# Self attention on tiles: 16 reciprocals on VectorE, spread over the heads' columns by GpSimd, blocks re-sorted

**Profiler page.** One profiled execution on the slowest core, in us unless ns is written; L12 is line 12 of the kernel. 1 busy time (PEld: TensorE's weight loads), 2 busy tenths in 40 slices (PEclk: granted clock), 3 DMA queues, 4 the chain that ended last, 5 costly groups with the idle time before them and its releaser, 6 DMA issues.

```text
span 1557.9 us, 38097 instructions
## 1 busy us (share of the span) xinstructions
PE 1383.9 (89%) x11646; PEld 1027.4 (66%) x11647; DVE 939.2 (60%) x2446; ACT 735.4 (47%) x2345; POOL 386.6 (25%) x900
## 2 busy tenths in 40 slices
PE   6999999985999387888869998999999998998999
PEld 4767766764999265566645666777767776676666
DVE  5889999963322488888760028888878786122300
ACT  4666666642443164455542216666666665211121
POOL 0112221220000655555410012434334332101000
PEclk9999999986999698888989999999999999999899
DMA  3111111243221100000400000000000000000000
GB/s 100 45 50 49 46 46 49 69 139 116 72 71 61 31 20 12 12 12 12 154 1 5 1 5 12 12 6 10 5 10 10 5 5 1 1 1 0 9 15 24
DMA packets 42771, 50.62 MB, mean 32 GB/s; under 512 B 4704, under 2 KB 36176, under 8 KB 42576
## 3 DMA queue, kind: packets, MB, share of 16 engines
q1 hardware_dynamic: 39056, 41.89, 8.7%
q0 software_dynamic: 3072, 7.34, 1.6%
q10 hardware_dynamic: 576, 0.52, 0.1%
HBM read 37.69 MB, written 12.06 MB: 32 GB/s over the span
## 4 chain that ended last, share of the span: by engine, by line
issue 37%; PE 35%; POOL 17%; DVE 8%; DMA 1%; POOLq 1%; SPq 1%; DVEq 0%; ACT 0%; ACTq 0%
PE psum L1396 7%; PE psum L1375 7%; PE psum L937 4%; PE psum L915 4%; PE psum L373 3%; PE psum L342 2%; DVE nmax L349 2%; POOL work L1021 2%; POOL junk L226 2%; DVE work L388 2%; PE psum L420 2%; POOL arena L1053 1%; POOL arena L1061 1%; POOL arena L1064 1%; PE psum L432 1%
## 5 line engine op out<-in xcount | busy, mean ns | idle before, releaser
L358 ACT ACTIVATE wa<-psum,nmax 112x375 f32<-112x375 f32 x512 | 286.7, 572 | 194.8 <-DVE nmax L349 176.7
L349 DVE TENSOR_REDUCE nmax<-psum 112x2 f32<-112x750 f32 x256 | 227.5, 930 | 42.0 <-PE psum L342 40.2
L373 PE MATMUL psum<-const,wa 112*125 112x112 f32 x1536 | 246.3, 284 | 3.5 <-DVE work L490 0.5
L373 PEld LDWEIGHTS psum<-const,wa 112*125 112x125 f32 x1536 | 201.3, 190 | 34.8 <-issue 22.8
L388 DVE COPY work<-psum 125x448 f32<-125x448 f32 x256 | 157.1, 615 | 4.8 <-PE psum L373 4.6
L285 PE MATMUL psum<-const,work 112*128 112x112 f32 x288 | 53.8, 292 | 81.1 <-DVE work L1143 42.2
L342 PE MATMUL psum<-work 32*112 32x375 f32 x1024 | 119.8, 521 | 5.2 <-issue 3.5
L226 POOL TENSOR_TENSOR junk<-const 1x1 f32<-1x1 f32 x240 | 46.1, 192 | 292.1 <-DMA slots_y<-work 153.8
L401 PEld LDWEIGHTS psum<-work 125*32 125x32 f32 x3072 | 70.0, 109 | 70.3 <-issue 55.3
L1396 PE MATMUL psum<-arena 128*112 128x256 f32 x512 | 113.2, 380 | 0.8 <-ACT arena L1385 0.6
L1396 PEld LDWEIGHTS psum<-arena 128*112 128x112 f32 x512 | 90.0, 177 | 22.9 <-issue 2.3
(11 more groups left out here) (231 smaller groups left out, 2554.6 us busy)
## 6 DMA issues: line engine op xcount, KB each, us to landing
work<-slots_x SPq DMA_DIRECT2D x35, 128.0 KB, 2.1
slots_y<-work SPq DMA_DIRECT2D x35, 128.0 KB, 1.7
arena<-in_w1e SPq DMA_DIRECT2D x16, 256.0 KB, 2.7
arena<-in_w2e SPq DMA_DIRECT2D x16, 256.0 KB, 3.0
work<-in_ctxT SPq DMA_DIRECT2D x16, 187.5 KB, 2.4
work<-in_ctx SPq DMA_DIRECT2D x16, 187.5 KB
wa<-in_a_li SPq DMA_DIRECT2D x2, 1024.0 KB, 9.4
arena<-in_a_li SPq DMA_DIRECT2D x2, 1024.0 KB, 8.3
```

The costliest lines, as they stand in the source:

```text
L349: ve.tensor_reduce(nmax[:, 2 * p:2 * p + 2], psS[0:S, r:r + 2, 0:L], AX.X, ALU.max, negate=True).then_inc(self.mx.sem, 1)
L358: ae.activation(self.Pr[:, 2 * (p % 4) + i, :], psS[0:S, r, 0:L], ACT.Exp, bias=nmax[:, 2 * p + i:2 * p + i + 1], accum_out=sums[:, bass.d ...
L373: ins = te.transpose(bank[0:LK, i * S:(i + 1) * S], self.Pr[:, 4 * (g % 2) + r, kb * LK:(kb + 1) * LK], ident[0:S, 0:S])
```

**Old kernel.**

| | before |
|---|---|
| device time, median of 3 | 1560.21 us (1559.91 to 1564.88) |
| profiled execution: its time / its span | 1559.72 us / 1557.9 us |
| PE busy | 1383.9 us (89%) |
| DVE busy | 939.2 us (60%) |
| ACT busy | 735.4 us (47%) |
| POOL busy | 386.6 us (25%) |

**Task.**

```python
def _mha(x, y, ...):                       # a1: y is x
    xn = _ln(x, lnx_g, lnx_b)
    yn = _ln(y, lny_g, lny_b)
    q = jnp.einsum('bsc,hcd->bhsd', xn, wq)
    k = jnp.einsum('btc,hcd->bhtd', yn, wk)
    v = jnp.einsum('btc,hcd->bhtd', yn, wv)
    a = jax.nn.softmax(jnp.einsum('bhsd,bhtd->bhst', q, k) * D ** (-0.5), axis=-1)
    if causal:
        a = a * mask
    o = jnp.einsum('bhst,bhtd->bhsd', a, v)
    o = o.transpose(0, 2, 1, 3).reshape(x.shape[0], x.shape[1], H * D)
    x_out = x + o @ li1_w + li1_b
    h = gelu(_ln(x_out, ln3_g, ln3_b) @ li2_w + li2_b)
    return x_out + h @ li3_w + li3_b
```

**Patch.**

`u_recip` now writes 16 reciprocals a row into the small tile `rsum`. A new function `u_spread` on GpSimd copies them, each 32 times, into the tile of 512 columns, and `u_rtr` waits for it. On VectorE the second maximum (`u_max(it, 1)`) moves ahead of `add_li1` and `nA.apply`, the statistics of `nB` ahead of `nD.apply`, and `nB.apply` ahead of `nC.apply`. On GpSimd `nB.power` comes before the spread and `nC.power` behind it, and `r1.finish` goes to the end of the iteration. Two further places of the diff, left out here, only break lines and merge two conditions.

```diff
@@ -1079,6 +1079,7 @@
         r1 = Residual("r1", nB, xb1, xs1, "ln1", "a1")
         c = lambda name, per=1, step=1: Counter(nc, "a1_" + name, per, step)
         u_xt, u_xtv, u_qp, u_q, u_kp, u_k, u_vp, u_v = c("xt"), c("xtv"), c("qp", 2), c("q", 2), c("kp"), c("k"), c("vp"), c("v")
+        u_sp = c("sp")
         u_s, u_mx, u_e, u_tr, u_pt, u_pv = c("s"), c("mx", 2), c("e", H), c("tr", 4), c("pt", 4), c("pv")
         u_rcp, u_ro, u_rv, u_on, u_li, u_xo, u_ht, u_htv = (c(x) for x in ("rcp", "ro", "rv", "on", "li", "xo", "ht", "htv"))
 
...
@@ -1136,15 +1137,22 @@
             ins.then_inc(u_pv.sem, 1)
 
         def u_recip(b):
-
             ve.wait_ge(*u_e(b))
+            if u_sp.due(b - 1):
+                ve.wait_ge(*u_sp(b - 1))
+            ve.reciprocal(rsum[:, :], sums[:, bass.ds(b * H, H)]).then_inc(u_rcp.sem, 1)
+
+        def u_spread(b):
+
+            ge.wait_ge(*u_rcp(b))
             if u_on.due(b - 1):
-                ve.wait_ge(*u_on(b - 1))
-            ve.reciprocal(Rs1[0:S, :].rearrange("p (h d) -> p h d", h=H),
-                          sums[:, bass.ds(b * H, H)].unsqueeze(2).broadcast_to([S, H, 32])).then_inc(u_rcp.sem, 1)
+                ge.wait_ge(*u_on(b - 1))
+            pool_gate()
+            ge.tensor_copy(Rs1[0:S, :].rearrange("p (h d) -> p h d", h=H),
+                           rsum[:, :].unsqueeze(2).broadcast_to([S, H, 32])).then_inc(u_sp.sem, 1)
 
         def u_rtr(b, bank):
-            te.wait_ge(*u_rcp(b))
+            te.wait_ge(*u_sp(b))
             transpose_blocks(Rs1[0:S, :], 4, S, bank).then_inc(u_ro.sem, 1)
 
         def u_rcopy(b, bank):
...
@@ -1300,14 +1308,14 @@
             if has(it + 3):
                 ve.wait_ge(*c_cmb(it + 3))
                 nA.statistics(it + 3, X[:, it + 3, :])
+            if has(it):
+                u_max(it, 1)
             if has(it - 1):
                 add_li1(it - 1, ring1.bank("li"))
             if has(it + 3):
                 if nB.c_xh.due(it + 2):
                     ve.wait_ge(*nB.c_xh(it + 2))
                 nA.apply(it + 3, X[:, it + 3, :], y0)
-            if has(it):
-                u_max(it, 1)
             if has(it + 1):
                 u_qcopy(it + 1, 0, ring1.bank("q0"))
             if has(it):
...
@@ -1319,13 +1327,13 @@
                 u_qcopy(it + 1, 1, ring1.bank("q1"))
             if has(it):
                 u_mask(it, 1, ring1.bank("t1"))
+            if has(it + 3):
+                ve.wait_ge(*nA.c_xh(it + 3))
+                nB.statistics(it + 3, y0)
             if has(it - 1):
                 if u_ht.due(it - 2):
                     ve.wait_ge(*u_ht(it - 2))
                 nD.apply(it - 1, XO[:, it - 1, :], xh3)
-            if has(it + 3):
-                ve.wait_ge(*nA.c_xh(it + 3))
-                nB.statistics(it + 3, y0)
             if has(it):
                 u_recip(it)
                 u_mask(it, 2, ring1.bank("t2"))
...
@@ -1334,14 +1342,14 @@
                 nC.statistics(it + 2, XA[:, it + 2, :])
             if has(it):
                 u_mask(it, 3, ring1.bank("t3"))
+            if has(it + 3):
+                if r1.xa.due(it + 2, 1):
+                    ve.wait_ge(*r1.xa(it + 2, 1))
+                nB.apply(it + 3, y0, xb1)
             if has(it + 2):
                 if u_xt.due(it + 1):
                     ve.wait_ge(*u_xt(it + 1))
                 nC.apply(it + 2, XA[:, it + 2, :], xh1)
-            if has(it + 3):
-                if r1.xa.due(it + 2, 1):
-                    ve.wait_ge(*r1.xa(it + 2, 1))
-                nB.apply(it + 3, y0, xb1)
 
         def a1_gpsimd(it):
             if has(it + 3):
...
@@ -1350,12 +1358,16 @@
                 gather(it + 4)
             if has(it - 1):
                 nD.power(it - 1)
-                r1.finish(it - 1, nD)
+            if has(it + 3):
+                nB.power(it + 3)
+            if has(it):
+                u_spread(it)
             if has(it + 2):
                 nC.power(it + 2)
             if has(it + 3):
-                nB.power(it + 3)
                 r1.affine(it + 3)
+            if has(it - 1):
+                r1.finish(it - 1, nD)
 
         class FeedForward:
             def __init__(self, tag, w1, bias, w2, func, ready, add, follows=None):
```

More of the change, by code:

```diff
@@ L1242, in copy_h @@
             return action
-        ring1 = Ring(li=(-1, u_xo, 1), q0=(1, u_q, 1), t0=(0, u_pt, 1), q1=(1, u_q, 2), t1=(0, u_pt, 2), k=(1, u_k, 1),
-                     h=(-1, u_htv, 1), t2=(0, u_pt, 3), t3=(0, u_pt, 4), r=(0, u_rv, 1), v=(1, u_v, 1), x=(2, u_xtv, 1))
+        ring1 = Ring(li=(-1, u_xo, 1), q0=(1, u_q, 1), t0=(0, u_pt, 1), q1=(1, u_q, 2), t1=(0, u_pt, 2),
+                     k=(1, u_k, 1), h=(-1, u_htv, 1), t2=(0, u_pt, 3), t3=(0, u_pt, 4), r=(0, u_rv, 1),
+                     v=(1, u_v, 1), x=(2, u_xtv, 1))
         li1 = project_out(OT1, a1_li1, u_on, u_li)
```

**Estimate beforehand.** The prediction took a loop through VectorE's wide reciprocal and TensorE to bound the self attention. With 14.3 us as the new period, 16 periods x 3.0 us gave 48 us, a little less for the ends: 1514 us, range 1503 to 1531.

**Outcome.** Faster: a run takes 3.5% less time than it did.

The changed kernel takes 1506.85 us (median of 4, 1501.41 to 1511.59); the kernel before took 1561.51 us beside it. The ratio is 0.9646, with a 95% interval of 0.9607 to 0.9685. The profiled execution took 1508.82 us, its span is 1506.9 us.

The account below looks back on a forecast made before the run.

Parts of the forecast that it names:

- the period falls by 1.9 + 1.5 us: Self attention: each period loses 1.9 us of TensorE's wait and 1.5 us of low clock, if the clock stays up.
- 1.9 us of TensorE's wait: TensorE's wait for the reciprocals shrinks from 2.8 to about 0.9 us, as 1.4 us replace 3.35.
- 1.5 us for the clock: TensorE at half clock behind its idle stretch costs about 1.5 us of most periods, saved if the clock stays up.
- The 3.0 us that the prediction multiplied by 16: Gain per period in the self attention: 16 periods x 3.0 us = 48 us, a little less for the ends.
- a floor of 14.3 us: New self attention period, taken because GpSimd's fixed order and short gaps lift its own round to some 14 us.
- the path through TensorE that the prediction named: Self attention loop: VectorE's 3.35 us reciprocal, then TensorE's transposes of the reciprocals, value projection, next tile's values and scores.
- The clock read from an early iteration: An early iteration shows the same loop in 15.84 us, transposes 0.57 instead of 0.98 us: clock costs about 1.5 us.
- 0.3 us a period for the earlier maximum: The second maximum, moved earlier on VectorE, may add 0.3 us to the fall of the period.
- 0.15 estimated: The narrow reciprocal of 16 columns on VectorE takes 0.15 us instead of 3.35 us for 512.
- the prediction's terms give 10.0: GpSimd's load in a period: busy 9.2 us before, and 0.8 us more with the change.
- the way to a slower kernel: Spread queues on GpSimd behind two gathers and two norms, transposes start 0.6 us later in 16 iterations: 1570 us; slower 0.02.
- a clock that does not recover: Case in which only TensorE's clock does not recover behind its wait: 1530 us; no separate chance given.

Follow-up runs that it names:

- the split alone: Narrow reciprocal on VectorE and spread on GpSimd added to the kernel before, both engines' blocks in the order of before: 1522.29 us against 1563.74, ratio 0.9734.

**Why the prediction was right.**

The prediction gave 1514 us with a range of 1503 to 1531; 1506.85 us was measured. The time was right, and one step of the reasoning was wrong.

**The main cause.** VectorE works through its blocks in a fixed order, and one round of it, with nothing but short pauses, takes 17.24 us: 14.7 us of work, 3.35 us of it the wide reciprocal, and 2.6 us of pauses of at most 0.5 us. That was measured with TensorE's idle stretch filled by a useless projection, its clock at the full rate and VectorE's work unchanged. In the kernel before, nine periods from the middle of the stage took 17.98 us on average, each 0.1 to 1.6 us over that bound; the excess went when the filled stretch kept the clock up. The change takes 3.1 us out of VectorE's round and also keeps the clock up, and the same nine periods take 14.11 us on average. Of the 3.87 us, 0.74 are what TensorE's filled stretch gives with VectorE's work as before, and the other 3.13 come with the change. The check the other way: with the wide reciprocal put back on VectorE, its result unused, while TensorE kept getting the spread one early, the kernel took 1553.25 us, so 46 of the 55 us were gone. TensorE did wait in that kernel as well, 1.8 us one step later, for VectorE.

**The step that failed** is the cause of the 3.4 us: "the period falls by 1.9 + 1.5 us", that is, 1.9 us of TensorE's wait for the reciprocal and 1.5 us for the clock behind it. Both facts were there: TensorE waited 2.8 us before and 0.18 us after, and the granted clock in the stage went from 0.88 on average to 1.00. But with the idle stretch filled that wait was 0.59 us and the clock 1.00, and the kernel won 14.8 us in all. Of its 15 distances together the trace has 9.1 us, 0.6 us each, and 0.74 us in the steady part, where the prediction had 1.5 us for the clock and a period of 15.8 us. The 3.1 us off VectorE entered the sum only as 1.9 us of TensorE's wait; VectorE's own round had no term. The sum came close by chance: 1.9 and 1.5 us were forecast, 3.1 us of VectorE's work and 0.7 us for the clock were there. The 3.0 us that the prediction multiplied by 16 come from neither, but from a floor of 14.3 us guessed from GpSimd's load; there too the number was near and its ground not shown.

What misled was a row with a releaser. TensorE's wait ended with the reciprocal, so it looked as if all of the period hung on that wait and the clock behind it. The question not asked was how long VectorE, on its side, waited for TensorE. In the kernel before it was little. Its waits between 560 and 720 us (engine, line, releaser: us in total, times, longest):

```profile
DVE work L277 <- POOL nB_stat L269: 4.6, 9, 0.5
DVE work L277 <- POOL nC_stat L269: 3.1, 9, 0.5
...
DVE work L1160 <- PE psum L1134: 2.3, 2, 1.2
...
DVE nmax L1099 <- PE psum L1093: 1.2, 6, 0.2
```

The last two are where the low clock reached VectorE: in most periods it waits 0.2 us for the scores, and in the three periods of 18.7 to 18.9 us it waits 1.1 to 1.3 us for the values. In one of these:

```profile
658.51 3.62 PE L1165 MATMUL psum<-wa,work 128*112 128x512 f32 x4
...
662.43 1.56 PE L1134 MATMUL psum<-work 112*32 112x112 f32 x32
...
664.22 0.62 DVE L1160 TENSOR_TENSOR work<-psum,work 128x448 f32<-128x448 f32 x1 [1.21 <-PE psum L1134]
```

At full clock the projection takes 1.95 and the values 0.97 us. So the path through TensorE that the prediction named was real, and at the low clock it was the longer one; but VectorE's round stood close under it, and so a faster TensorE alone gains only 0.74 us a period. In the changed kernel:

```profile
DVE work L1123 <- PE psum L1116: 9.0, 11, 0.8
DVE work L1168 <- PE psum L1135: 6.5, 12, 0.6
```

Now VectorE waits 0.8 and 0.6 us for TensorE in each iteration: its whole round is no longer what sets the period.

**The clock read from an early iteration.** The 15.84 us between the first two transposes of the reciprocals were taken as the loop at full clock. The steady loop at full clock, with TensorE's idle stretch filled, took 17.24 us, so most of the 1.4 us is something else, and it lies on VectorE. Its combine of the gathered rows took 1.35 us in the early iteration and 1.84 us in the steady loop, and three pauses of the steady round, 0.27 us ahead of the combine and twice 0.23 us within the statistics, are missing there. That is 1.2 us. Why they are missing was not settled.

**The two halves of the change.** The narrow reciprocal and the spread alone, with the blocks in the order of before, took 1522.29 us, 41 us less than before. The re-sorting alone took 1551.38 us, 12 us less, where the prediction had 0.3 us a period for the earlier maximum (5 us). With the narrow reciprocal, the spread and GpSimd's new order, but VectorE's order of before, it was 1510.09 us, not told apart from the changed kernel. So on top of the split it is mostly GpSimd's order that counts. With the old one the spread stands behind `r1.finish`. TensorE then waits 1.4 us for it, in three of nine periods the clock falls behind that wait and the period is 16.2 us instead of 14.67, and the spread in turn holds up the power of `nC`, for which VectorE waits 0.61 us instead of 0.33.

**The estimates.** The narrow reciprocal takes 0.25 us (0.15 estimated), the spread 0.60 us as in the other stage. The steady period is 14.10 us, where the prediction took 14.3 from GpSimd's fixed order. In a period GpSimd is busy 10.8 us (61.33 of 80 us), where the prediction's terms give 10.0, and it still stands 1.1 us for VectorE's statistics of `nC` and 0.9 us for those of `nA`. So its load does not fill the period. What sets it is a chain through several engines, whose longest piece is GpSimd's. In the changed kernel:

```profile
632.10 1.09 DVE L1100 TENSOR_REDUCE nmax<-psum 112x8 f32<-112x896 f32 x1 [0.21 <-PE psum L1094]
```

```profile
634.13 0.19 POOL L264 TENSOR_TENSOR nA_stat<-nA_stat,const 112x1 f32<-112x1 f32 x1 [0.94 <-DVE nA_stat L258]
...
637.23 0.93 POOL L1021 DMA_INDIRECT work<-slots_y,idx_b  x1 [0.31 <-issue]
638.18 0.20 POOL L264 TENSOR_TENSOR nD_stat<-nD_stat,const 112x1 f32<-112x1 f32 x1
...
639.07 0.41 DVE L277 TENSOR_SCALAR work<-arena,nD_stat 112x256 f32 x1 [0.31 <-POOL nD_stat L269]
...
640.00 0.60 POOL L1151 COPY work<-rsum 112x512 f32<-112x512 f32 x1
```

From `nA.power`, which waits for statistics behind the first maximum, GpSimd runs over the gather to `nD.power` without a gap of over 0.31 us; VectorE's `nD.apply` waits for that, and TensorE's transposes of `h` wait 0.90 us for it and begin at 639.63. Behind them follow the transposes of the exponentials, mask 2 and the statistics of `nC` on VectorE, `nC.power` on GpSimd, `nC.apply` on VectorE (it ends at 643.54), and from 643.60 on TensorE's transposes, values and scores, which release the next first maximum at 646.20: 14.10 us in all. The spread is not on this chain: it ends at 640.60, and the transposes of the reciprocals begin at 640.99, behind the copy of `h` on ScalarE. With VectorE's blocks in the order of before (1510.09 us) it is on the chain (TensorE waits 1.0 us for it), and GpSimd stands 1.1 us ahead of `nB.power` for VectorE; that this kernel has the same period, 14.12 us, therefore does not show that GpSimd alone sets it. How much of the 14.10 us the gather is worth stays open. Against a large share speaks that the first two periods without one are still 13.79 and 13.60 us, before they fall to 12.46 and 12.09 at the end. With the gather at the end of GpSimd's iteration VectorE waited 8.4 us for the rows and the kernel took 1625.47 us, which does not settle it.

**The rivals.** In the way to a slower kernel, the spread queues on GpSimd and the transposes start 0.6 us later than before. With the old order on GpSimd the spread did queue behind `r1.finish`, but TensorE's wait was 1.4 us, half of the 2.8 us of before, and the kernel was 41 us faster. In the changed kernel TensorE does not wait for the spread at all. The other one, a clock that does not recover (1530 us), did not come about: 1.00 was granted throughout the steady stretch.

**What to carry to other kernels.**

Where engines run fixed orders in a ring, a long wait with a named releaser does not make the waiting engine the loop: look at the waits of the releaser. If they are short, its own busy time in program order lies close under the period, and what is taken off it counts until another chain is the longest; a faster waiting engine gains no more than the distance between the two. A test that fills the waiting engine's idle time and leaves the releaser alone shows the bound for little work. When work moves to a third engine, place it there ahead of what nobody waits for (here `r1.finish`), and see whose short steps it delays (here the power of `nC`); and before moving a transfer later, see who wants its data first.

**What the runs showed of the hardware.**

A VectorE operation of 0.41 us took 0.88 us where GpSimd's affine began at its start. In the kernel before, `nC.apply` took 0.41 us in all 16 iterations, beside GpSimd's powers on one column; in the changed kernel it begins together with GpSimd's multiplication of 256 columns in `r1.affine`:

```profile
628.55 0.88 DVE L277 TENSOR_SCALAR work<-arena,nC_stat 112x256 f32 x1
628.56 0.72 POOL L1050 TENSOR_TENSOR work<-work,first 112x256 f32<-112x256 f32 x1
...
629.49 0.41 PE L285 MATMUL psum<-const,work 112*128 112x112 f32 x2 [0.27 <-DVE work L277]
```

All 16 took 0.74 to 0.88 us. With VectorE's order of before and GpSimd's new one, 15 of the 16 took 0.41 to 0.42 us, and the one that began together with a GpSimd instruction of 256 columns took 0.86. In the changed kernel TensorE's transposes wait 0.27 us for this result. What that costs is not seen: the kernel in which it takes 0.41 us has the same steady period (14.12 us against 14.10). The Trainium skill (SBUF — State Buffer, "SBUF: two separate sides") states that VectorE and GpSimd share one pair of SBUF ports as an exclusive lock that the first to start holds for its whole instruction. The trace agrees in kind: VectorE's instruction takes 0.47 us more than alone and ends 0.15 us after GpSimd's. The Trainium skill's page names VectorE operations in a two-port mode or with two SBUF inputs as those that lock; this one has one SBUF tensor input, and whether it runs in such a mode no run here shows. Nor does the trace tell which of the two held the ports: they begin within 0.01 us.

The granted clock of TensorE fell from 1.00 to 0.50 behind the steady idle stretches of 2.8 us in the kernel before (the projection behind took up to 3.6 us instead of 1.95), and also behind one of 1.8 us when the wide reciprocal was put back: 0.68 granted over the 3.1 us that followed, with the projection at 2.77 us. With the split alone TensorE idles 1.4 us in each period; the clock fell behind it in three of nine and stayed at 1.00 in the others. Behind 0.59 us where the idle stretch was filled, and behind 0.90 us in the changed kernel, it stayed at 1.00. The stretch alone does not decide: behind the stage's second one, of 2.63 us, it stayed at 1.00 too (over the 2.5 us from 569.50). The Trainium skill (TensorE: Matmul & The Clock Gate, "What's actually happening") has two levels, 1.2 and 2.4 GHz; 0.50 and 1.00 in these rows are those two.

The reciprocal on VectorE costs 3.35 us for 512 columns and 0.25 us for 16, so 6.25 ns a column ((3.35 - 0.25) us / 496), while GpSimd copies 512 columns out of 16 in 0.60 us.
